# The second attention layer adds and normalises the three sums of the expert layer itself

### What is the reference?

```python
def _layernorm(x, axis=-1, eps=1e-05):
    m = jnp.mean(x, axis=axis, keepdims=True)
    v = jnp.var(x, axis=axis, keepdims=True)
    return (x - m) / jnp.sqrt(v + eps)
...
    x = _layernorm(x + _L0_attn_ref(x, L0_attn_w_qkv, L0_attn_b_qkv, L0_attn_w_out, L0_attn_b_out), axis=-1)
    x = _layernorm(x + _L0_ffn_ref(x, L0_ffn_gate_w, L0_ffn_w1, L0_ffn_w2, L0_ffn_shared_gu, L0_ffn_shared_down), axis=-1)
    x = _layernorm(x + _L1_attn_ref(x, L1_attn_Wq, L1_attn_bq, L1_attn_Wk, L1_attn_bk, L1_attn_Wv, L1_attn_bv, L1_attn_Wo, L1_attn_bo), axis=-1)
    x = _layernorm(x + _L1_ffn_ref(x, L1_ffn_gate_w, L1_ffn_w_gate, L1_ffn_w_up, L1_ffn_w_down), axis=-1)
```

```python
        q = hidden_state @ Wq + bq
        k = hidden_state @ Wk + bk
        v = hidden_state @ Wv + bv
        q = q.reshape(b, s, NH, HD).transpose(0, 2, 1, 3)
        scale = 1.0 / jnp.sqrt(jnp.float32(HD))
        scores = jnp.einsum('bhqd,bkd->bhqk', q, k) * scale
        probs = jax.nn.softmax(scores, axis=-1)
        out = jnp.einsum('bhqk,bkd->bhqd', probs, v)
        out = out.transpose(0, 2, 1, 3).reshape(b, s, NH * HD)
        return out @ Wo + bo
```

### What was edited?

The last pass of the expert layer is gone. The second attention is given the three sums. It works them three sequences ahead: GpSimd adds them in two steps into one of five kept buffers (`x_kept`), VectorE takes the statistics, GpSimd makes the factors, and ScalarE scales in place. The kept rows are then turned, and used as residual, without a second load. The loop starts one step earlier (`FIRST` = -3). Turns and projections of the second attention now share one bank, `ps_x0`, at other slots; the bank set free is a third one for the maximum scores, and the turns of the maxima go through those three banks in a fixed rotation. The clearing of the query stack comes after that first step. The first attention is as before.

```diff
-    E_BANKS, M_BANKS = (2, 3) if causal else (3, 2)
+    E_BANKS, M_BANKS = (2, 3) if causal else (3, 3)
     row_parts = [(0, 0), (0, P), (1, 0), (2, 0)] if causal else [(qb, 0) for qb in range(TB)]
     NM = row_parts[-1][0] + 1
     last_of_part = [qb == TB - 1 or row_parts[qb + 1][0] != row_parts[qb][0] for qb in range(TB)]
-    V_AT, XT_AT = ((4, 5), (7, 8)) if causal else ((4,), (8, 9))
-    QK_AT, OT_AT, Y_AT, MAX_AT = 10, (7, 8), (11, 12), 1
+    V_AT, XT_AT = ((4, 5), (7, 8)) if causal else ((4,), (0, 1))
+    QK_AT = (10, 11, 12, 13) if causal else (3, 5, 9)
+    OT_AT, Y_AT, MAX_AT = (7, 8), (11, 12), 1
+    TERMS, KEPT = len(x_in), 5
+    ADD_AT, STATS_AT, VAR_AT, RSTD_AT, NORM_AT = (1, 3), 6, 10, 10, (12, 13)
+    FIRST = -2 if causal else -3
...
-    def m_bank(part):
-        return part % M_BANKS
+    def next_group(b, g):
+        return (b, g + 1) if g + 1 < GROUPS else (b + 1, 0)
+    bank_uses = []
+    for b in range(-2, NB + 1):
+        for s in range(H):
+            bm, hm = (b, s + LEAD) if s + LEAD < H else (b + 1, s + LEAD - H)
+            parts_here = range(NM) if exists(bm) else ()
+            bank_uses += [("max", (bm * H + hm) * NM + part) for part in parts_here if part < 2]
+            bt, gt = next_group(b, s // GH)
+            if not causal and s % GH == MAX_AT and exists(bt):
+                bank_uses.append(("turn", bt * GROUPS + gt))
+            bank_uses += [("max", (bm * H + hm) * NM + part) for part in parts_here if part >= 2]
+    place_of = {use: i for i, use in enumerate(bank_uses)}
+    def m_bank(use):
+        return place_of[use] % M_BANKS
...
+            terms = sb("x_terms", [P, TERMS, TB, D])
+            xs = sb("x_kept", [P, KEPT, TB, D])
...
-        x1_ps = psum("ps_x1", 1)
+        x1_ps = psum("ps_x1", 1) if causal else x0_ps
...
+        def m_emptied(use):
+            i = place_of[use] - M_BANKS
+            if i < 0:
+                return m_reduced, 0
+            kind, n = bank_uses[i]
+            return (m_reduced if kind == "max" else mx_split), n + 1
...
+                                if causal:
+                                    pe.wait_ge(xn_landed, (b + 3) * DMA)
+                                else:
+                                    pe.wait_ge(x_normed, (b + 3) * len(NORM_AT))
+                                x = xn if causal else xs[:, (b + 2) % KEPT]
...
-                                    ps = bank("x1", (mx_split, bt * GROUPS + gt + 1))
+                                    if causal:
+                                        ps = bank("x1", (mx_split, bt * GROUPS + gt + 1))
+                                    else:
+                                        at(pe, *m_emptied(("turn", bt * GROUPS + gt)))
+                                        ps = m_ps[:, m_bank(("turn", bt * GROUPS + gt)), :]
...
+                        if not causal and s in NORM_AT and exists(b + 3):
+                            half = NORM_AT.index(s) * (TB // 2)
+                            act.wait_ge(x_scaled, 2 * (b + 4))
+                            for n in range(half, half + TB // 2):
+                                x = xs[:, (b + 3) % KEPT, n, :]
+                                ins = act.activation(x, x, ACT.Identity, bias=x_offset[:, n:n + 1], scale=x_rstd[:, n:n + 1])
+                            ins.then_inc(x_normed, 1)
...
+                        if not causal and s in ADD_AT and exists(b + 3):
+                            c = b + 3
+                            kept = xs[:, c % KEPT]
+                            if s == ADD_AT[0]:
+                                pool.wait_ge(xn_landed, (c + 1) * TERMS * DMA)
+                                at(pool, y_evac, (c - KEPT + 1) * 2)
+                                pool.tensor_tensor(kept, terms[:, 0], terms[:, 1], ALU.add).then_inc(x_added, 1)
+                            else:
+                                pool.wait_ge(x_added, 2 * c + 1)
+                                pool.tensor_tensor(kept, kept, terms[:, 2], ALU.add).then_inc(x_added, 1)
+                        if not causal and s == RSTD_AT and exists(b + 3):
+                            c = b + 3
+                            pool.wait_ge(x_var, c + 1)
+                            at(pool, x_normed, c * len(NORM_AT))
+                            pool.tensor_tensor(x_rstd[:], x_veps[:], x_half[:], ALU.pow).then_inc(x_scaled, 1)
+                            pool.wait_ge(x_scaled, 2 * c + 1)
+                            pool.tensor_tensor(x_offset[:], x_minus[:], x_rstd[:], ALU.mult).then_inc(x_scaled, 1)
                         if s == 8 and exists(b - 1):
-                            pool.wait_ge(xr_landed, b * DMA)
-                            pool.tensor_tensor(xr[:], xr[:], spread(bo[:], [[0, TB], [1, D]]), ALU.add).then_inc(xr_biased, 1)
+                            x = xr[:] if causal else xs[:, (b - 1) % KEPT]
+                            if causal:
+                                pool.wait_ge(xr_landed, b * DMA)
+                            else:
+                                pool.wait_ge(xt_turned, b * KC)
+                            pool.tensor_tensor(x, x, spread(bo[:], [[0, TB], [1, D]]), ALU.add).then_inc(xr_biased, 1)
...
+                for b in range(FIRST, NB + 1):
+                    if b == -2:
+                        pool.memset(qs[:].bitcast(F32), 0.0).then_inc(const_made, 1)
...
+                        if not causal and s == 6 and exists(b + 4):
+                            sp.wait_ge(x_added, 2 * (b + 4))
+                            for n in range(TERMS):
+                                sp.dma_start(terms[:, n], rows(x_in[n], b + 4)).then_inc(xn_landed, DMA)
...
+                        if causal and s == 5 and exists(b - 1):
                             at(sp, y_evac, (b - 1) * 2)
-                            sp.dma_start(xr[:], rows(x_in, b - 1)).then_inc(xr_landed, DMA)
+                            sp.dma_start(xr[:], rows(x_in[0], b - 1)).then_inc(xr_landed, DMA)
```

More of the change, by code:

```diff
@@ L289, in body @@
                     free = dict(zip(("x0", "x1"), x_start(b)))
+                    if not causal:
+                        free["x0"] = free["x1"] if b > 0 else free["x0"]
                     def bank(which, emptied):
-                        at(pe, *free[which])
-                        free[which] = emptied
+                        kept = which if causal else "x0"
+                        at(pe, *free[kept])
+                        free[kept] = emptied
                         return (x1_ps if which == "x1" else x0_ps)[:, 0, :]
@@ L538, in body @@
                             act.activation(dst, x0_ps[0:n, 0, :], ACT.Identity, bias=bqk[0:n, i:i + 1]).then_inc(qk_evac, 1)
-                for b in range(-2, NB + 1):
+                for b in range(FIRST, NB + 1):
                     body(b)
@@ L671, in body @@
                                     dve.wait_ge(m_scored, n + 1)
-                                    dve.tensor_reduce(col, m_ps[:, m_bank(part), 0:(qb + 1) * P], AX.X, ALU.max).then_inc(m_reduced, 1)
-                for b in range(-2, NB + 1):
+                                    dve.tensor_reduce(col, m_ps[:, m_bank(("max", n)), 0:(qb + 1) * P], AX.X, ALU.max).then_inc(m_reduced, 1)
+                for b in range(FIRST, NB + 1):
                     body(b)
@@ L818, in body @@
                             sp.dma_start(rows(x_out, b - 1), yo[:]).then_inc(stored, DMA)
-                for b in range(-2, NB + 1):
+                if not causal:
+                    for n in range(TERMS):
+                        sp.dma_start(terms[:, n], rows(x_in[n], 0)).then_inc(xn_landed, DMA)
+                for b in range(FIRST, NB + 1):
                     body(b)
@@ L1397, in mixture_layer @@
     ROW, ID = D + E + 4, D + E
-    SUMS = 3
+    SUMS = len(sums)
     XW = 3
@@ new lines, in mixture_layer, with per_expert @@
+    with ExitStack() as experts:
+        def per_expert(n, shape, dt=F32):
+            return experts.enter_context(nc.sbuf_tensor(f"{name}_{n}", shape, dt))
+        w = per_expert("w", [P, E, 2 * BLOCK], F32R)
+        ident = per_expert("identity", [P, P])
+        base = per_expert("base", [P, E])
+        first = per_expert("first_row", [P, E])
+        is_owner = per_expert("is_owner", [P, TILES, E], BF16)
+        w_at = per_expert("w_at", [P, TILES], I32)
+        row_at = per_expert("row_at", [P, TILES], I32)
+        pad_at = per_expert("pad_at", [P, E], I32)
@@ L2091, in mixture_layer @@
[L2091 to L2096 removed]
+            ws_up = [sb(f"w_shared_up_{p}", [P, SHARED, KC, 2 * P], F32R) for p in ("hi", "lo")]
+            ws_down = [sb(f"w_shared_down_{p}", [P, SHARED, D], F32R) for p in ("hi", "lo")]
@@ new lines, in mixture_layer @@
+            wg = sb("w_gate", [P, KC, 2, E], F32R)
+            wg_raw = sb("w_gate_raw", [P, KC * E])
+            staging = sb("staging", [P, STAGES, BLOCK])
+            xw = [sb(f"x_rows_{i}", [P, TB, ROW]) for i in range(XW)]
```

(187 more changed lines are left out.)

1123 lines of the change are left out of this document (431 added, 692 removed).

### What does the profiler show before the change?

One profiled execution on the slowest core, in us unless ns is written; L12 is line 12 of the kernel. 1 busy time (PEld: TensorE's weight loads), 2 busy tenths in 40 slices (PEclk: granted clock), 3 DMA queues, 4 the chain that ended last, 5 costly groups with the idle time before them and its releaser, 6 DMA issues. The chain is left out here.

```text
span 3553.7 us, 60273 instructions
## 1 busy us (share of the span) xinstructions
PE 2931.3 (82%) x19160; PEld 2156.7 (61%) x19160; DVE 2217.0 (62%) x5293; ACT 1827.6 (51%) x3453; POOL 1562.8 (44%) x1720
## 2 busy tenths in 40 slices
PE   5999999999977664899999039999999999996575
PEld 4677777777655554899999014454554554446565
DVE  4666676767745446344444648778778777874476
ACT  2555555555543331566666326656656665662154
POOL 5464545555427777688887410111111011013456
PEclk9999999999988887899999559999999999995588
DMA  4656565656525556688888942322322322214432
GB/s 95 118 103 132 102 130 94 128 103 129 100 79 175 199 202 222 135 144 143 146 144 136 296 143 61 66 54 69 75 55 61 75 63 60 64 40 137 150 104 85
DMA packets 296877, 410.21 MB, mean 115 GB/s; under 512 B 37246, under 2 KB 243583, under 8 KB 287360
## 3 DMA queue, kind: packets, MB, share of 16 engines
q1 hardware_dynamic: 238592, 317.44, 37.6%
q0 software_dynamic: 57984, 88.91, 12.2%
HBM read 214.31 MB, written 189.27 MB: 114 GB/s over the span
## 5 line engine op out<-in xcount | busy, mean ns | idle before, releaser
L480 ACT ACTIVATE l_probs<-l_ps_exp 128x512 f32<-128x512 f32 (+1 forms) x1792 | 952.3, 568 | 721.3 <-PE l_ps_exp L342 718.4
L319 PE MATMUL l_ps_max<-l_k_stack,l_q_stack 126*128 126x512 f32 (+3 forms) x2048 | 769.8, 395 | 78.5 <-DVE l_row_max L658 25.7
L658 DVE TENSOR_REDUCE l_row_max<-l_ps_max 128x1 f32<-128x512 f32 x1024 | 681.4, 686 | 226.2 <-PE l_ps_max L319 209.4
L342 PE MATMUL l_ps_exp<-l_q_stack,l_k_stack 128*128 128x512 f32 (+3 forms) x2048 | 695.1, 381 | 11.0 <-ACT l_probs L480 10.3
L319 PEld LDWEIGHTS l_ps_max<-l_k_stack,l_q_stack 126*128 126x128 f32 x2048 | 393.5, 192 | 290.2 <-DVE l_row_max L658 193.4
L366 PE MATMUL l_ps_o<-l_probs,l_v_ones 128*32 128x512 f32 (+3 forms) x4096 | 466.3, 528 | 21.3 <-POOL l_probs L707 11.7
L342 PEld LDWEIGHTS l_ps_exp<-l_q_stack,l_k_stack 128*128 128x128 f32 x2048 | 371.2, 192 | 109.9 <-ACT l_probs L480 43.6
L734 POOL TENSOR_TENSOR l_x_residual<-l_x_residual,l_b_out 128x1024 f32<-128x1024 f32 x32 | 76.3, 2385 | 706.0 <-DMA l_x_residual<-x 706.0
L707 POOL TENSOR_SCALAR_AFFINE_SELECT l_probs<-l_probs 128x384 f32<-128x384 f32 (+1 forms) x512 | 197.6, 411 | 331.5 <-ACT l_probs L480 331.5
L1801 POOL DMA_INDIRECT e_sorted_rows<-e_x_rows,e_positions x256 | 278.0, 1086 | 99.7 <-issue 76.8
L2050 POOL DMA_INDIRECT e_sum<-e_y_tile,e_x_tile x181 | 281.1, 1553 | 65.7 <-issue 50.5
(11 more groups left out here) (315 smaller groups left out, 6833.3 us busy)
## 6 DMA issues: line engine op xcount, KB each, us to landing
l_q_stack<-l_q_stacked SPq DMA_DIRECT2D x384, 128.0 KB, 4.9
e_x_tile<-e_sorted_rows SPq DMA_DIRECT2D x272, 138.0 KB
l_q_stacked<-l_q_parts SPq DMA_DIRECT2D x32, 1024.0 KB, 5.8
l_k_stack<-l_k_stacked SPq DMA_DIRECT2D x192, 128.0 KB, 7.1
l_x_to_turn<-x SPq DMA_DIRECT2D x32, 512.0 KB, 5.3
l_k_stacked<-l_k_parts SPq DMA_DIRECT2D x16, 1024.0 KB, 4.9
l_x_residual<-x SPq DMA_DIRECT2D x32, 512.0 KB, 6.6
x<-l_y_out SPq DMA_DIRECT2D x32, 512.0 KB, 5.2
```

Source lines behind the costliest of these rows:

```text
L319: mm = pe.matmul(m_ps[:, m_bank(part), col:col + w], qs[0:MAX_ROW, hm, qb * P:(qb + 1) * P], kr, start=True, stop=not causal)
L342: mm = pe.matmul(e_ps[:, e_bank(s, bk), col:col + w], kr, qs[:, s, q0:S], start=True, stop=True)
L480: act.activation(probs[:, g % 2, j, c * S:c * S + width[c]], e_ps[:, e_bank(s, c), 0:width[c]], ACT.Exp, scale=SCALE).then_inc(e_exped, 1)
L658: dve.tensor_reduce(col, m_ps[:, m_bank(part), :], AX.X, ALU.max).then_inc(m_reduced, 1)
```

### What were the times without the change?

| what | us |
|---|---|
| time, median of 3 runs | 3555.66 |
| lowest and highest run | 3554.28, 3556.66 |
| the profiled execution's own time | 3555.5 |
| its span | 3553.7 |
| busy: PE, DVE, ACT, POOL | 2931.3, 2217.0, 1827.6, 1562.8 |
| of 2250 to 3050, inside the second attention: PE, DVE, ACT, POOL busy | 750.36, 632.23, 489.16, 93.15 |
| the same stretch: granted clock of TensorE, share of full speed | 1.00 |
| one sequence in the last pass, DVE: two additions, four statistics, four aggregations | 1.23 each, 1.41, 0.38 |
| clearing of the query stack by POOL, at the start of the second attention | 6.93 |

### What did the forecast say?

It took TensorE's idle pass and, in the loop, TensorE and VectorE waiting for each other over two banks as the limits. Kernel before, pass, start and loop: 3555.7 - 101.6 + 14 - 45 = 3423 us, range 3380 to 3475.

### Did it help?

New time over old: 0.9539, so faster.

The changed kernel takes 3392.48 us (median of 4 runs, 3383.62 to 3396.11), the kernel before 3554.97 us beside it. The ratio is 0.9539, 95% interval 0.9524 to 0.9554: 162.5 us less.

What follows compares the result with a forecast made beforehand.

Steps and rivals of the forecast that it cites:

- The pass: Between expert layer and second attention: TensorE idle from 1973.2 to 2074.8 us, all 101.6 us to come off.
- The start: Start of the second attention: chain from asking for first rows to turning them grows from 3.7 to 18 us, plus 14.
- clearing of the query stack: At the second attention's start: 6.9 us of clearing moves behind the first rows' chain, but runs beside TensorE's projections.
- The loop: Second attention's steady loop, 4.27 us a head: a third maximum bank saves 0.18 us a head, times 256, minus 45 us.
- TensorE's gap: Second attention's loop: true TensorE gap before score weight loads, 0.3 us a head; a third bank should take much of it.
- this discount: In the loop: only part of 0.3 us a head gained, against 0.16 us a head of new VectorE work.
- The single turning bank: Second attention's loop: one bank carries at most about one use a head and should have been emptied each time.
- the strongest way to a slower kernel: Loop: turning-bank waits, larger GpSimd adds and VectorE work add 0.4 us a head, 102 us, giving 3570; slower: chance 0.03.
- the two last stretches: From last row maximum to the last layer's first turn, then to the end; the forecast sum had no term for them.

### Why was the prediction right in its range, and 31 us too high?

The forecast was 3423 us, with a range of 3380 to 3475. The kernel takes 3392.5 us. Below, the loop is the time from the first to the last row maximum of the second attention, and a bank is one of the buffers that TensorE writes its results into. The main cause of the gain is twofold, and the halves are nearly equal. The last pass of the expert layer went, 99.5 us up to the start of the next layer, of which a longer start took back 15.4. And a third bank for the maximum scores shortened the second attention's loop from 1063.9 to 987.0 us: with that bank alone taken out again, it went back to 1065.5 us and the kernel from 3392.5 to 3472.7. With the new banks and slots but the pass left in, the kernel took 3478.1 us, 80.7 less than the kernel before beside it.

- **The pass, said to give 101.6 us: right.** The traces show 99.5. The pass kept the DMA engines 98% busy and TensorE idle, and no other work took its place. Its loads started at 1973.2 us and the next layer at 2074.8; now the next layer starts at 1975.3.
- **The start, said to grow by 14 us: right.** The first rows are turned 17.2 us after they are asked for, said to be 18, where it was 3.7. Up to the first maximum it is 15.4 us more. The 6.93 us clearing of the query stack, said to run beside the projections, ran beside the scaling and the turns and ended 0.5 us before the first projection; that it was hidden was right, what hid it was not.
- **The loop, said to give 0.18 us a head or 45 us: the mis-sized term.** (0.18 times 256 heads is 46.) It gave 76.9 us, 0.30 us a head. The mechanism was the right one, two banks for which TensorE and VectorE wait on each other. The size came from TensorE's gap, put at 0.3 us a head, of which the third bank was to fill only part while VectorE's new work of 0.16 us a head stood against it. Both halves of this discount were wrong. The new banks and slots alone shortened the loop by 81.7 us, 0.32 us a head. And the new work, 31 us of VectorE inside the loop, left the loop 4.8 us longer with three banks and 9.6 with two, differences too small to be told from noise. A second set of the same statistics, 21.5 us more inside the loop, left it 3.7 us longer. VectorE was busy 632.23 of 800 us in the stretch before, and most of the new work went into the rest.
- **TensorE's gap did not bound the gain either.** The gain equals the 0.3 us of the gap, but the gap did not close. By the matmul records, whose ends are modelled, TensorE stood without a matmul for 0.26 us a head before and still for 0.15 after. The other 0.19 us of the gain came off time that the records count as busy, 4.00 us a head before and 3.81 after, at the same granted clock of 1.00. With the third bank alone taken out, both went back, to 0.23 and 4.02. Why matmuls count as busy for longer with two banks is not shown.
- **The single turning bank, said to be emptied in time: right.** With two maximum banks, going from two turning banks and old slots to one and new slots lowered the time by 15.8 us, and the traced loop was 8.0 us shorter, not longer. TensorE's turns waited 15.5 of 700 us for the single bank to be emptied, where they had waited 15.4 for the two. So the strongest way to a slower kernel, 0.4 us a head of waits on that bank, did not come about.
- **The sum.** The loop gave 31.9 us more than its term. The pass, the start and the two last stretches gave 5.0 less than theirs (2.1, 1.4 and 1.5), so the profiled pair differs by 159.5 us where 132.6 were forecast. The profiled execution of the changed kernel, 3396.11 us, is itself 3.6 above its median.

The Trainium skill, page "Perfetto Trace Analysis", section "Identifying Performance Opportunities", says that a gap which repeats on the engine that should be saturated can mean too little SBUF or PSUM for the next tile. The traces agree: TensorE's weight loads waited 117.6 of 700 us for the maxima before and 54.0 after, and 103.4 again with the third bank alone taken out. Before and after, the second attention holds eight banks by its code, 2 or 3 for maxima, 3 for exponentials, 1 for the sums, 2 or 1 for turns. The page "PSUM — Partial Sum Buffer", section "PSUM: the matmul accumulator", of the same skill gives eight as all there are; no run here asks for a ninth. By that page, then, the third maximum bank had to come from one of the other uses, and it came from the turning banks.

What stays open is which of the changed loop's remaining waits sets its pace. TensorE's matmuls count as busy for 673.35 of 700 us, VectorE for 596.78, and 54.0 us of TensorE's weight loads still end on a maximum. No kernel was run with a fourth bank for the maxima, nor with one turning bank at the old slots, so what the new slots do apart from the merged bank is not known.

### What carries over to other kernels?

Where two engines hand over tiles and each shows idle time before the other, count buffers before counting work: the engine that looks loaded can take more work, and one more bank can be worth more than the gap that it closes in the records. Here it was worth about 0.30 us of 4.26 a head, while the gap went only from 0.26 to 0.15. So take the gap as a sign that a bank is missing, not as the bound of what the bank gives. Look for the bank among those used rarely, and spread their uses to one per step, in slots chosen so that each is emptied before the next. A pass that only adds and normalises between layers is worth moving into the next layer's loop even where it takes every engine but TensorE some time there, since in the loop its work runs beside the matmuls and only the first sequence's chain is left in the open, here 17.2 us.

### What did the runs show of the hardware?

GpSimd had to do much more in the loop, 146.88 us busy in 700 instead of 81.31, in adds of 128x1024 that take 2.39 us each. The maxima of VectorE, which read 128x512 from a bank, did not become longer on average for it: 686 ns before and 682 after. Between the new banks alone (GpSimd busy for 86.82 of 700 us) and the new banks with the fusion it was 683 and 682 ns.
